# A Mamba scan and router kernel: the weighted input formed on TensorE, the output copy on ScalarE

## The chip, the cores and the metric

The kernel runs on one Trainium2 chip with 8 cores. One launch is timed; the time is the device time of the slowest core in microseconds (us). Core c works on batch c >> 1 and on one half (2048) of the 4096 channels; nothing is exchanged between cores. Time before: 1629.99 us, the median of three runs (1629.6 to 1631.57).

## What is computed

```python
xn = layernorm(x)                            # (4, 2048, 4096), no scale or shift
# attention part (selective scan), D_INNER 4096, 16 states, rank 128
xp = xn @ x_proj_w.T                         # dt_in (128), B (16), C (16)
dt = softplus(dt_in @ dt_proj_w.T + dt_proj_b)
h_t = exp(dt_t * A) * h_(t-1) + dt_t * B_t * xn_t   # per channel and state
y = sum_n h_t[n] * C_t[n] + D * xn
# router part, 64 experts, top 8
scores = softmax(xn @ router_weight.T + router_bias)
w_dense = scores, kept for the 8 largest of a token
out = x + y + xn * w_sum + w_dense @ expert_bias
```

x itself is mean + xn / rstd, so the output is a scan result, plus D * xn, plus xn times one weight of the token (w_sum + 1 / rstd), plus a product of [w_dense, mean] with [expert_bias, 1].

## The kernel before

**Tiling.** Tokens go in 4 blocks of 512 (k), each 4 tiles of 128 (r = 4k + c). Channels go in 16 groups of 128 (dc). A group step g = 16k + dc has 8 pairs of states (j), so the main loop has 512 steps q = 8g + j. In a step:
- ScalarE makes exp(dt * A) for two states (`act_exp`, L676), 128x512 each.
- TensorE makes the scan's input dt * B * x for the next step by products of transposed u with diagonals of B (`pe_b`, L460), into one of two PSUM tiles `be`.
- VectorE runs two scans of 512 (`dve_scan`, L799) into `hE`, a ring of 3.
- GpSimd multiplies both by C (`pool_c`, L881) into `hC`, a ring of 5.
- TensorE adds the result of two steps earlier (LAG = 2) to the output tile `acc` with identity products (`pe_s`, L489), on four 64x64 tiles of the array: `ch` is the half of the rows, `h` the half of the columns.

**Per group.** At j = 0 of `pe_s` the sum begins with the bias mix (L475) and the D term (L481). GpSimd makes u = dt * xn (`pool_u`, L868) at j = 2 and the weighted input w * xn (`pool_f`, L892) at j = 6 from rows `xnp` and broadcast weights `wsb` that DMAs bring. VectorE adds `acc` and the weighted input (`dve_fin`, L806) between two scans two steps after the group's end, and SyncE stores the result. The dt product is at j = 1 of TensorE's program, the transposes of u at j = 4; both, and all other small products, share one PSUM bank `scr`, whose order of use `scratch_order` fixes.

**The next block's inputs.** While block k runs, the four tiles of block k + 1 are prepared. `slots(q)` gives each tile c a phase ph = s - 27c (s is the step in the block): statistics on VectorE at ph 0 to 7 (`dve_bn`, L742, one 512-column piece a step), normalization on ScalarE at 10 to 19 (`act_norm`), transposes and projections on TensorE at 12 to 30, with copies on ScalarE (`act_ev`) and spills of normalized columns to the tensor `xns` by SyncE (`sp_spill`), then the router: `act_xp`, `pe_xt2`, `dve_mx` at 33, `act_sm` and `act_mean` at 35, `dve_w` at 35, `pe_wt` at 36, `act_wt` at 38, and DMAs `sp_bc`, `sp_wr`, `sp_ws`. In the last group of a block ScalarE builds the diagonals of B for the next (`act_diag`, L637).

**The router tail on VectorE** (`dve_w`, L757 to L767): reciprocal, a masked multiply-add of the 128x64 scores e (L763), reciprocal, a [128,1] multiply-add (L766) and a 128x64 multiply (L767) into `wdt`.

**Order.** Every engine's program is written by hand in one order with semaphore waits; nothing is reordered by a planner. The first block's inputs are made in a prologue, where `xt_of(2)` lies in the space of `bd` and `xt_of(3)` in that of `crep`. All DMAs are issued by SyncE on one queue, in the order of `sync_program`.

Of the kernel before, what the change touches and what calls it, by code (L numbers as in the profile page):

```python
# [23 lines left out]
HT = TB // 2  # L24

# [4 lines left out]
def scratch_order():  # L30
# [12 lines left out]
    for q in range(NQ):  # L43
# [6 lines left out]
        if k + 1 < NK:  # L50
            for c in range(NTT):
# [5 lines left out]
                if ph == 36:  # L57
                    add(("wt", r))
# [16 lines left out]
def build_program():  # L75
# [13 lines left out]
    d_xn = nc.dram_tensor("xns", [DH, S], F32)  # L89

# [36 lines left out]
    xnp = sb("xnp", [128, 2 * TB])  # L127
    xnt = sb("xnt", [128, 2 * TB])
    wsb = sb("wsb", [128, 2 * HT])
# [26 lines left out]
    l_ws = (sem("l_ws0"), sem("l_ws1"))  # L156
    l_xp = (sem("l_xp0"), sem("l_xp1"))
# [9 lines left out]
    a_ev0, a_set, a_e1 = sem("a_ev0"), sem("a_set"), sem("a_e1")  # L167
    a_md, a_ml = sem("a_md"), sem("a_ml")

    v_sc, v_fin, v_mx, v_w = sem("v_sc"), sem("v_fin"), sem("v_mx"), sem("v_w")  # L170
# [3 lines left out]
    g_set, g_w, g_c, g_u, g_f = sem("g_set"), sem("g_w"), sem("g_c"), sem("g_u"), sem("g_f")  # L174
# [36 lines left out]

    def pair(t):
        return t.rearrange("p (h t) -> p h t", h=2)
# [10 lines left out]
    def sp_x(r):  # L224
        if r >= NTT:
            if r - NTT < 2:
                SY.wait_ge(p_tr0, 8 * (r - NTT + 1))
            else:
                SY.wait_ge(p_scr, filled(("tr", r - 2, 7)))
        SY.dma_start(xt_of(r), d_x[r * 128 : (r + 1) * 128, :]).then_inc(l_x[r & 3], 16)  # L230
# [15 lines left out]

    def sp_bc(r):
# [11 lines left out]
    def sp_ws(k):  # L259
        SY.wait_ge(l_wr[0], 32 * (k + 1))  # L260
        SY.wait_ge(l_wr[1], 32 * (k + 1))
        if k >= 2:
            SY.wait_ge(g_f, (k - 1) * NDC)
# [15 lines left out]
    def sp_xn(g):  # L279
# [5 lines left out]
        if g >= 2:  # L285
            SY.wait_ge(g_u, g - 1)
            SY.wait_ge(p_s, (g - 2) * NJ + 1)
# [3 lines left out]
    def sp_xp(g):  # L291
        k, dc = divmod(g, NDC)
        if g >= 2:
            SY.wait_ge(g_f, g - 1)
        for h in (0, 1):
            SY.dma_start(pair(half(xnp, g & 1)[h * 64 : h * 64 + 64, :]),
                         bass.AP(d_xn, dc * 128 * S + k * TB + h * HT,
                                 [[S, 64], [64 * S, 2], [1, HT]])).then_inc(l_xp[g & 1], 16)

    def sp_out(g):  # L300
        k, dc = divmod(g, NDC)
        SY.wait_ge(v_fin, g + 1)
# [4 lines left out]
    def sync_program():  # L307
# [10 lines left out]
        for r in range(NTT):  # L318
# [4 lines left out]
            if r == 1:  # L323
                SY.dma_start(crep[:, 0:DH], d_dtw[:, :]).then_inc(l_dw, 16)
                SY.dma_start(crep[0:NE, DH : 2 * DH], d_eb[:, :]).then_inc(l_dw, 16)
            if r == 2:
# [7 lines left out]
        SY.wait_ge(p_tr0, 8 * NTT)  # L334
        sp_reload(0, 0)
        sp_wr(NTT - 1)
        sp_reload(0, 1)
        sp_xp(0)
# [624 lines left out]
```

## Time and profile before

The profiled execution took 1632.59 us, of which the span from the first to the last instruction of the slowest core (core 4) is 1630.9 us. The eight cores' spans are 1624.4 to 1630.9 us and their mean granted TensorE clock is 0.966 to 0.970.

| | busy us | share of the span | instructions |
|---|---|---|---|
| TensorE products | 1374.3 | 84% | 18512 |
| VectorE | 1420.1 | 87% | 1401 |
| ScalarE | 1071.4 | 66% | 2330 |
| GpSimd | 1366.7 | 84% | 651 |

The largest lines are the scans (1241.7 us, 1024 of 1263 ns), the C products (1203.3 us, 512 of 2373 ns), the exponentials (674.3 us), the input products (610.8 us) and the sums (566.5 us). DMA moved 126.90 MB.

How to read it: busy time of an engine is the union of its instructions. TensorE's products are pipelined, so their mean duration is a latency and not a pace. A row of a timeline has start, duration, engine, line, operation, written and read tiles, and how many instructions are merged in it; what stands in brackets is the idle time ahead of it and who ended it.

### The profile page before, as it was taken

How to read it: one execution, taken by the hardware profiler on the slowest of the kernel's cores; microseconds unless marked ns; L12 is line 12 of the kernel's file. 1: busy time of each engine (PE TensorE's matmuls, PEld its weight loads, DVE VectorE, ACT ScalarE, POOL GpSimd, SP SyncE). 2: the span in 40 equal slices, each digit the busy share in tenths (PEclk: the TensorE clock that was granted, in tenths of full speed). 3: DMA queues.
4: the chain of work that ended last, by engine and by line, in shares of the span. 5: the costliest groups of instructions: out<-in, count | busy, mean ns of one | idle time of the engine just before them, and what ended most of it. 6: DMA issues, size and time to landing. Idle time of an engine off the chain costs nothing.

```text
span 1630.9 us, 50484 instructions; the slowest of 8 cores (1624.4 to 1630.9 us)
## 1 busy us (share of the span) xinstructions
PE 1374.3 (84%) x18512; PEld 959.6 (59%) x18576; DVE 1420.1 (87%) x1401; ACT 1071.4 (66%) x2330; POOL 1366.7 (84%) x651
## 2 busy tenths in 40 slices
PE   0557989898987899989897898989899788888887
PEld 0445656565665666656565565656566566666664
DVE  4558898989898999989888989898989899999997
ACT  2555767676777767676768676767676855555553
POOL 1017988797988988888898898979798899999998
PEclk9879999999999999999999999999999999999999
DMA  7665322222225322323234322222121411111110
GB/s 250 160 156 148 79 67 66 73 60 86 60 86 140 65 83 52 99 47 92 54 95 105 74 60 80 59 86 61 41 60 32 143 41 41 41 41 41 40 35 15
DMA packets 124036, 126.90 MB, mean 78 GB/s; under 512 B 75346, under 2 KB 108754, under 8 KB 121554
## 3 DMA queue, kind: packets, MB, share of 16 engines
q1 hardware_dynamic: 123794, 123.66, 29.3%
q8 instruction: 153, 2.51, 0.7%
q14 instruction: 89, 0.73, 0.2%
HBM read 89.80 MB, written 33.82 MB: 76 GB/s over the span
## 4 chain that ended last, share of the span: by engine, by line
PE 43%; issue 17%; ACT 14%; DVE 12%; POOL 7%; DMA 3%; another core or an unknown queue 1%; SPq 1%; ACTq 0%; POOLq 0%; DVEq 0%
PE be L460 17%; PE acc L489 15%; DVE ring L799 8%; ACT ring L676 6%; POOL ring L881 6%; PE scr L390 3%; PE fpj L410 3%; ACT bd L637 3%; DVE bns L742 2%; DMA xt_sb<-x 2%; PE acc L481 2%; PE scr L440 1%; POOL us L868 1%; PE acc L475 1%
## 5 line engine op out<-in xcount | busy, mean ns | idle before, releaser
L799 DVE TENSOR_TENSOR_SCAN ring<-ring,hst,be 128x512 f32<-128x512 f32 x1024 | 1241.7, 1263 | 136.3 <-PE be L460 64.8
L881 POOL TENSOR_TENSOR ring<-ring,crep 128x1024 f32<-128x1024 f32 x512 | 1203.3, 2373 | 154.3 <-DVE ring L799 151.0
L676 ACT ACTIVATE ring<-dts,a_neg 128x512 f32<-128x512 f32 x1024 | 674.3, 711 | 52.0 <-DVE ring L799 51.8
L460 PE MATMUL be<-bd,uts 64*128 64x128 f32 x8192 | 610.8, 290 | 73.5 <-DVE ring L799 65.7
L460 PEld LDWEIGHTS be<-bd,uts 64*128 64x128 f32 x8192 | 513.9, 192 | 205.5 <-issue 204.7
L489 PE MATMUL acc<-ring,idf 64*64 64x256 f32 x8192 | 566.5, 392 | 36.1 <-POOL ring L881 30.0
L489 PEld LDWEIGHTS acc<-ring,idf 64*64 64x64 f32 x8192 | 280.2, 134 | 166.6 <-issue 57.6
L410 PE MATMUL fpj<-wcat,xn 128*128 128x224 bf16 x512 | 90.6, 271 | 43.3 <-ACT stg L573 34.8
L568 ACT ACTIVATE xn<-scr 128x512 bf16<-128x512 f32 x96 | 57.1, 594 | 104.1 <-PE fpj L410 94.4
L868 POOL TENSOR_TENSOR us<-dts,xnt 128x512 f32<-128x512 f32 x64 | 82.5, 1288 | 38.0 <-ACT dts L649 30.4
L661 ACT ACTIVATE hst<-ring 128x2 f32<-128x2 f32 x384 | 75.7, 197 | 54.0 <-DVE ring L799 53.9
L646 ACT ACTIVATE dts<-scr,bvec_sb 128x512 f32<-128x512 f32 x64 | 43.9, 686 | 96.5 <-remote 95.8
L655 ACT ACTIVATE uts<-scr 128x512 f32<-128x512 f32 x64 | 38.1, 595 | 100.6 <-PE scr L440 100.6
L410 PEld LDWEIGHTS fpj<-wcat,xn 128*128 128x128 bf16 x512 | 43.5, 101 | 82.7 <-issue 78.5
L742 DVE BATCH_NORM_STATS2 bns<-xt_sb 128x6 f32<-128x512 f32 x112 | 73.9, 670 | 17.1 <-DMA xt_sb<-x 17.1
L390 PE MATMUL scr<-idf,xt_sb 128*128 128x128 f32 x384 | 62.4, 285 | 26.4 <-ACT dts L646 15.7
L892 POOL TENSOR_TENSOR f<-wsb,xnp 128x512 f32<-128x512 f32 x64 | 81.9, 1279 | 0.0
L390 PEld LDWEIGHTS scr<-idf,xt_sb 128*128 128x128 f32 x384 | 40.3, 141 | 56.0 <-issue 56.0
L555 ACT ACTIVATE xt_sb<-xt_sb,mom 128x1024 f32<-128x1024 f32 x56 | 68.6, 1230 | 0.1
L637 ACT ACTIVATE bd<-id,bnat 128x64 f32<-128x64 f32 x192 | 48.3, 342 | 6.5 <-PE be L460 6.5
L806 DVE TENSOR_TENSOR f<-acc,f 128x512 f32<-128x512 f32 x64 | 43.0, 672 | 7.0 <-PE acc L489 6.2
L440 PE MATMUL scr<-idf,us 128*128 128x128 f32 x256 | 42.8, 291 | 7.2 <-POOL us L868 6.3
(78 smaller groups left out, 480.3 us busy)
## 6 DMA issues: line engine op xcount, KB each, us to landing
xt_sb<-x SPq DMA_DIRECT2D x14, 2048.0 KB, 10.6
xns<-stg SPq DMA_DIRECT2D x128, 128.0 KB, 2.6
xnt<-xns SPq DMA_DIRECT2D x64, 256.0 KB, 3.6
crep<-bcs SPq DMA_DIRECT2D x32, 512.0 KB, 4.9
xnp<-xns SPq DMA_DIRECT2D x128, 128.0 KB, 3.1
out<-f SPq DMA_DIRECT2D x128, 128.0 KB, 2.6
ring<-wcat SPq DMA_DIRECT2D x4, 896.0 KB, 15.9
bd<-x SPq DMA_DIRECT2D x1, 2048.0 KB, 30.7
```

What stands on the lines that cost most here:

```text
L390: ti = T.transpose(out[:, m * 128 : (m + 1) * 128], xt_of(r)[:, (4 * i + m) * 128 : (4 * i + m + 1) * 128], idf[:])
L410: mi = T.matmul(fpj[:, 0:224], half(xn16, i & 1)[:, m * 128 : (m + 1) * 128], wc3[:, dc, :], start=(dc == 0), stop=False, skip_group_check ...
L460: mi = T.matmul(be[q & 1][:, h * 512 + c * 128 : h * 512 + (c + 1) * 128], half(uts, g & 1)[h * 64 : h * 64 + 64, c * 128 : (c + 1) * 128] ...
L489: mi = T.matmul(acc[h * 64 : h * 64 + 64, ch * 512 : ch * 512 + HT], idf[ch * 64 : ch * 64 + 64, ch * 64 : ch * 64 + 64], half(hC[q % 5], ...
L637: ai = A.activation(diag_of(j, c).rearrange("p (t n) -> p n t", n=2)[:, i, :], id64[:], AF.Copy, bias=0.0, scale=bnat[:, col : col + 1])
L661: A.activation(hst[:, dc * N + 2 * j : dc * N + 2 * j + 2], pair(hE[q % 3])[:, :, TB - 1], AF.Copy, bias=0.0, scale=1.0).then_inc(a_he, 1)
L676: A.activation(half(aE[q % 3], i), half(dts, g & 1), AF.Exp, bias=0.0, scale=a_neg[:, n : n + 1]).then_inc(a_ex, 1)
L742: vi = V.bn_stats(bns[:, m * 6 : m * 6 + 6], xt_of(r)[:, m * 512 : (m + 1) * 512])
L799: V.tensor_tensor_scan(half(hE[q % 3], i), half(aE[q % 3], i), be[q & 1].rearrange("p (t n) -> p n t", n=2)[:, i, :], hst[:, n : n + 1], O ...
L868: G.tensor_tensor(half(us, g & 1).rearrange("p (c h t) -> p h c t", c=NTT, h=2), half(dts, g & 1).rearrange("p (h c t) -> p h c t", c=NTT, ...
L881: G.tensor_tensor(hC[q % 5], hE[q % 3], crep[:, j * 1024 : (j + 1) * 1024], Op.mult).then_inc(g_c, 1)
L892: G.tensor_tensor(pair(half(f1, g & 1)), wsb[:, (k & 1) * HT : (k & 1) * HT + HT].unsqueeze(1).to_broadcast([128, 2, HT]), pair(half(xnp, ...
```

## The change

It takes the product of weights and rows from GpSimd and the output sum from VectorE. Normalized rows are stored to a new tensor `xts` by token (`sp_ts`), and come back per group as `xtk`: 64 tokens on the partitions, 64 channels in a piece of 256 bytes (`sp_xk`, in place of `sp_xp`). Once per block GpSimd multiplies an identity with the broadcast weights into eight 64x64 diagonals for each half of the partitions (`pool_d`, 128x512, in place of 16 `pool_f`). At j = 5 TensorE adds 32 products of `xtk` with those diagonals to `acc`; the D term moves to j = 4. The sums of two states can now be issued apart, and `sums_on` spreads those at a group's start: none in one step, three halves in each of the next two. `dve_fin` becomes a copy on ScalarE (`act_fin`, at j = 4 of the next group), and the store moves from j = 4 to j = 6. In the router tail the [128,1] multiply-add and the 128x64 multiply move to ScalarE (`act_w`, ph 37), `dve_w` goes to ph 36, `act_mean` to 24, `pe_wt` to 39, `act_wt` to 41 and the DMAs behind them by three.

```diff
+DJ = 4
+FJ = 5
...
+    def sums_on(q):
+        m = q - LAG
+        if m % NJ == 0 and 0 < m < NQ:
+            return []
+        if m % NJ == 1 and m > 1:
+            return [(m - 1, 0), (m - 1, 1), (m, 0)]
+        if m % NJ == 2 and m > 2:
+            return [(m - 1, 1), (m, 0), (m, 1)]
+        return [(m, 0), (m, 1)]
...
+    def sp_ts(r):
+        SY.wait_ge(a_n, 4 * r + 2)
+        SY.dma_start(d_xt[r * 128 : (r + 1) * 128, :], xt_of(r)[:, 0:DH]).then_inc(l_ts[r & 1], 16)
...
-        for h in (0, 1):
-            SY.dma_start(wsb[h * 64 : h * 64 + 64, (k & 1) * HT : (k & 1) * HT + HT],
-                         bass.AP(d_ws, k * TB + h * HT, [[0, 64], [1, HT]])).then_inc(l_ws[k & 1], 16)
+        if k:
+            SY.wait_ge(g_d, k)
+        SY.dma_start(wsb[:], bass.AP(d_ws, k * TB, [[0, 128], [1, TB]])).then_inc(l_ws, 16)
...
+    def sp_xk(g):
...
         if g >= 2:
-            SY.wait_ge(g_f, g - 1)
...
+            SY.wait_ge(p_s, (g - 2) * NJ + FJ + 1)
+        for ch in (0, 1):
+            SY.dma_start(half(xtk, g & 1)[ch * 64 : ch * 64 + 64, :].rearrange("p (e d) -> p e d", e=8),
+                         bass.AP(d_xt, k * TB * DH + dc * 128 + ch * 64,
+                                 [[DH, 64], [64 * DH, 8], [1, 64]])).then_inc(l_xk[g & 1], 16)
...
         SY.wait_ge(p_tr0, 8 * NTT)
+        SY.wait_ge(l_ts[1], 32)
         sp_reload(0, 0)
...
+        if j == FJ and i == 0:
+            T.wait_ge(l_xk[g & 1], 32 * (g // 2 + 1))
+            T.wait_ge(g_d, k + 1)
+            for c in range(NTT):
+                for ch in (0, 1):
+                    for h in (0, 1):
+                        T.matmul(acc[h * 64 : h * 64 + 64, ch * 512 + c * 64 : ch * 512 + c * 64 + 64],
+                                 half(xtk, g & 1)[ch * 64 : ch * 64 + 64,
+                                                  (2 * c + h) * 64 : (2 * c + h) * 64 + 64],
+                                 half(wdg, k & 1)[ch * 64 : ch * 64 + 64,
+                                                  h * HT + c * 64 : h * HT + c * 64 + 64],
+                                 start=False, stop=False)
...
+    def act_w(r):
+        A.wait_ge(v_w, r + 1)
+        A.activation(wdt[:, 0:NE], e64[:], AF.Copy, bias=0.0, scale=smx[:, 11:12])
+        A.activation(wdt[:, 96:97], smx[:, 10:11], AF.Identity, bias=smx[:, 12:13],
+                     scale=smx[:, 11:12]).then_inc(a_w, 1)
...
+    def act_fin(g):
+        A.wait_ge(p_s, (g + 1) * NJ)
+        if g >= 2:
+            A.wait_ge(l_out[g & 1], 32 * (g // 2))
+        A.activation(pair(half(f1, g & 1)), pair(acc[:])[:, :, 0:HT], AF.Copy,
+                     bias=0.0, scale=1.0).then_inc(a_fin, 1)
...
-        V.reciprocal(smx[:, 11:12], smx[:, 9:10]).then_inc(v_loc, 1)
-        V.scalar_tensor_tensor(e64[:], lg, smx[:, 7:8], e64[:], Op.is_ge, Op.mult).then_inc(v_loc, 1)
-        V.reciprocal(smx[:, 12:13], mo(r, 5)).then_inc(v_loc, 1)
-        V.wait_ge(v_loc, 4 * r + 4)
-        V.scalar_tensor_tensor(wdt[:, 96:97], smx[:, 10:11], smx[:, 11:12], smx[:, 12:13], Op.mult, Op.add)
-        V.tensor_scalar(wdt[:, 0:NE], e64[:], smx[:, 11:12], None, Op.mult).then_inc(v_w, 1)
+        V.reciprocal(smx[:, 11:12], smx[:, 9:10])
+        V.reciprocal(smx[:, 12:13], mo(r, 5))
+        V.scalar_tensor_tensor(e64[:], lg, smx[:, 7:8], e64[:], Op.is_ge, Op.mult).then_inc(v_w, 1)
...
+    def pool_d(k):
+        G.wait_ge(l_ws, 16 * (k + 1))
+        if k >= 2:
+            G.wait_ge(p_s, ((k - 1) * NDC - 1) * NJ + FJ + 1)
+        G.tensor_tensor(half(wdg, k & 1).rearrange("p (e t) -> p e t", e=8),
+                        id64[:].unsqueeze(1).to_broadcast([128, 8, 64]),
+                        wsb.rearrange("p (e t) -> p e t", e=8), Op.mult).then_inc(g_d, 1)
```

## Rows read from the trace of the kernel before

**Rows 1.** Busy by stretch: start:end, us, busy of the engines (instructions), clock, DMA share, GB/s.
```profile
508.62:897.81 389.19, 343.11 (x4632) 236.44 (x4647) 350.34 (x336) 276.29 (x637) 339.55 (x161) 0.97 0.31 77
...
1286.70:1630.90 344.20, 299.12 (x4358) 211.29 (x4370) 317.32 (x273) 191.72 (x302) 337.26 (x160) 0.99 0.16 40
```

**Rows 2.** The same view for five single groups: TensorE, its loads, VectorE, ScalarE, GpSimd.
```profile
554.65:578.40 23.75, 22.70 (x312) 15.63 (x309) 19.99 (x17) 17.41 (x36) 21.66 (x12) 1.00 0.30 68
...
601.76:627.22 25.46, 20.01 (x270) 13.97 (x272) 24.76 (x30) 18.39 (x45) 20.43 (x11) 0.93 0.13 33
...
674.52:702.14 27.62, 20.80 (x287) 13.91 (x284) 27.31 (x32) 17.36 (x46) 21.53 (x11) 0.99 0.34 81
...
871.12:897.81 26.69, 19.54 (x286) 13.75 (x285) 20.07 (x18) 26.57 (x88) 23.32 (x13) 1.00 0.63 146
1347.54:1368.60 21.06, 18.72 (x276) 13.29 (x280) 19.86 (x19) 12.15 (x19) 21.06 (x11) 1.00 0.16 40
```

**Rows 3.** Groups of instructions by line and shape: busy us, mean ns, idle before.
```profile
L799 DVE TENSOR_TENSOR_SCAN ring<-ring,hst,be 128x512 f32<-128x512 f32 x1024 | 1241.7, 1263 | 136.3 <-PE be L460 64.8 <-ACT hst L661 29.2 <-ACT ring L676 21.8
...
L460 PE MATMUL be<-bd,uts 64*128 64x128 f32 x8192 | 610.8, 290 | 73.5 <-DVE ring L799 65.7 <-issue 5.8 <-DVE bd L784 0.9
...
L460 PEld LDWEIGHTS be<-bd,uts 64*128 64x128 f32 x8192 | 513.9, 192 | 205.5 <-issue 204.7
L489 PEld LDWEIGHTS acc<-ring,idf 64*64 64x64 f32 x8192 | 280.2, 134 | 166.6 <-issue 57.6
...
L806 DVE TENSOR_TENSOR f<-acc,f 128x512 f32<-128x512 f32 x64 | 43.0, 672 | 7.0 <-PE acc L489 6.2
...
L655 ACT ACTIVATE uts<-scr 128x512 f32<-128x512 f32 x64 | 38.1, 595 | 100.6 <-PE scr L440 100.6
```

**Rows 4.** Timeline of the last stage, TensorE and GpSimd.
```profile
1349.53 1.31 POOL L892 TENSOR_TENSOR f<-wsb,xnp 128x512 f32<-128x512 f32 x1
1350.76 9.37 POOL L881 TENSOR_TENSOR ring<-ring,crep 128x1024 f32<-128x1024 f32 x4
...
1354.64 1.16 PE L460 MATMUL be<-bd,uts 64*128 64x128 f32 x16 [0.25 <-issue]
...
1357.53 1.16 PE L460 MATMUL be<-bd,uts 64*128 64x128 f32 x16
1358.62 1.09 PE L489 MATMUL acc<-ring,idf 64*64 64x256 f32 x16
1359.64 0.60 PE L460 MATMUL be<-bd,uts 64*128 64x128 f32 x6
```

**Rows 5.** Timeline cut to 1358.60 to 1358.66, the start of a sum.
```profile
1358.62 0.45 PE L489 MATMUL acc<-ring,idf 64*64 64x256 f32 x4
...
1358.62 0.15 PEld L489 LDWEIGHTS acc<-ring,idf 64*64 64x64 f32 x4
```

**Rows 6.** Timeline of a router tail, VectorE and GpSimd.
```profile
614.48 0.39 DVE L763 SCALAR_TENSOR_TENSOR e<-xpn,smx,e 128x64 f32<-128x64 f32 x1
...
615.05 2.09 DVE L766 SCALAR_TENSOR_TENSOR wdt<-smx 128x1 f32<-128x1 f32 x1
...
617.23 1.27 DVE L799 TENSOR_TENSOR_SCAN ring<-ring,hst,be 128x512 f32<-128x512 f32 x1
...
614.76 2.37 POOL L881 TENSOR_TENSOR ring<-ring,crep 128x1024 f32<-128x1024 f32 x1
```

**Rows 7.** Waits of the whole span: waited for, us in total, times, longest.
```profile
PE acc L475 <- DVE f L806: 21.8, 18, 3.3
```

**Rows 8.** Prologue: DMA issues of the page, timeline, and a piece of the chain.
```profile
xt_sb<-x SPq DMA_DIRECT2D x14, 2048.0 KB, 10.6
...
81.97 0.48 SPq L230 DMA_DIRECT2D xt_sb<-x  x1
...
94.84 0.60 ACT L573 ACTIVATE stg<-be 128x512 f32<-128x512 f32 x1 [4.50 <-DMA xns<-stg]
...
119.19 13.82 DMA xnt<-xns
```

More of the change, by code:

```diff
@@ L229, in sp_x @@
                 SY.wait_ge(p_scr, filled(("tr", r - 2, 7)))
+            SY.wait_ge(l_ts[r & 1], 16 * (r // 2 if r >= 6 else 1))
         SY.dma_start(xt_of(r), d_x[r * 128 : (r + 1) * 128, :]).then_inc(l_x[r & 3], 16)
@@ L346, in sync_program @@
             if j == 1 and g + 1 < NG:
-                sp_xp(g + 1)
-            if j == 4 and g >= 1:
+                sp_xk(g + 1)
+            if j == 6 and g >= 1:
                 sp_out(g - 1)
@@ L360, in sync_program @@
                     sp_bc(r)
-                if ph == 40:
+                if ph == 43:
                     sp_wr(r)
-                if ph == 41 and r % NTT == NTT - 1:
+                if ph == 44 and r % NTT == NTT - 1:
                     sp_ws(r // NTT)
@@ L463, in pe_b, with pe_s @@
         mi.then_inc(p_b, 1)
-    def pe_s(q):
+    def pe_s(q, i):
         g, j = divmod(q, NJ)
         k, dc = divmod(g, NDC)
-        if j == 0:
+        if j == 0 and i == 0:
             if g >= 1:
-                T.wait_ge(v_fin, g)
+                T.wait_ge(a_fin, g)
             for ch in (0, 1):
@@ L477, in pe_s @@
                              half(wd16, k & 1)[:, h * HT : (h + 1) * HT], start=True, stop=False)
+        if j == DJ and i == 0:
             T.wait_ge(l_xn[g & 1], 16 * (g // 2 + 1))
@@ L522, in tensor_program @@
             if q >= LAG:
-                pe_s(q - LAG)
+                for m, i in sums_on(q):
+                    pe_s(m, i)
             if j == 1 and g + 1 < NG:
@@ L534, in tensor_program @@
                     pe_xt2(r)
-                if ph == 36:
+                if ph == 39:
                     pe_wt(r)
-        for q in range(NQ - LAG, NQ):
-            pe_s(q)
+        for q in range(NQ, NQ + LAG):
+            for m, i in sums_on(q):
+                pe_s(m, i)
     def act_chain(r):
@@ L691, in scalar_program @@
             for p in range(4):
+                if r >= 1 and p == 3:
+                    act_w(r - 1)
                 act_ev(r, 2 * p)
@@ L705, in scalar_program @@
         act_mean(NTT - 1)
+        act_w(NTT - 1)
         act_wt(NTT - 1)
@@ L714, in scalar_program @@
                 act_dt(g + 1)
+            if j == 4 and g >= 1:
+                act_fin(g - 1)
             if j == 6 and g + 1 < NG:
@@ L727, in scalar_program @@
                     act_xp(r)
+                if ph == 24:
+                    act_mean(r)
                 if ph == 35:
@@ L730, in scalar_program @@
                     act_sm(r)
-                    act_mean(r)
-                if ph == 38:
+                if ph == 37:
+                    act_w(r)
+                if ph == 41:
                     act_wt(r)
+        act_fin(NG - 1)
     def dve_bn(r, m):
@@ L801, in dve_scan @@
                              hst[:, n : n + 1], Op.mult, Op.add).then_inc(v_sc, 1)
-    def dve_fin(g):
-        V.wait_ge(p_s, (g + 1) * NJ)
-        V.wait_ge(g_f, g + 1)
-        V.tensor_tensor(pair(half(f1, g & 1)), pair(acc[:])[:, :, 0:HT], pair(half(f1, g & 1)),
-                        Op.add).then_inc(v_fin, 1)
     def vector_program():
@@ L848, in vector_program @@
             dve_scan(q, 0)
-            if j == LAG and g >= 1:
-                dve_fin(g - 1)
             dve_scan(q, 1)
@@ L911, in gpsimd_program @@
                 pool_u(g + 1)
-            if j == 6:
-                pool_f(g)
+            if j == 1 and g % NDC == 0:
+                pool_d(g // NDC)
     sync_program()
```

79 lines of the change are left out of this document (35 added, 44 removed).

## The prediction

> **What bounds the kernel now.** I read the busy time of the engines by stretch first [rows 1]. The program has a prologue (until the first scan), three middle stages of 16 channel groups (the second is shown, 389 us; the other two look alike) and a last stage of 344 us. In the last stage the reader is to see GpSimd at 337 of 344 us with nothing else that high. In the middle stages no engine is full: VectorE 350, TensorE 343 and GpSimd 340 of 389 us. There a mean hides who is late, so I cut them at the first scan of each group [rows 2]. Then the picture is sharp, and it repeats from stage to stage: seven of the 16 groups are like the one at 554.65, where TensorE is busy 22.70 of 23.75 us; the four that carry a router tail, as those at 601.76 and 674.52, have VectorE at 24.76 of 25.46 and 27.31 of 27.62; one (871.12) is ScalarE's, 26.57 of 26.69, because it builds the diagonals of the next block. The other four are mixed. So an edit that takes work from VectorE and gives it to TensorE pays in some groups and costs in others, and the sum has to be made by group.
>
> **Last stage.** Its period is 21.06 us [rows 2]. GpSimd runs eight C products and two 512-column products: four C products take 9.37 us, and the weighted input product moves the next one by 1.23 us (1349.53 to 1350.76) [rows 4]. Eight C products and two of those come to the period, so GpSimd is back to back. The change removes one: 21.06 - 1.23 = 19.8 us. VectorE needs 16 scans; their mean is 1263 ns with overlap, about 1.20 us from start to start (VectorE is busy 19.86 in the period with an output sum of 0.67 [rows 2, 3]), so 19.2 us. TensorE is the question. Its pure pace is visible where it catches up: input products at 1357.53 and 1359.64, 2.11 us for one step (input products 1.16, sums 1.09, overlapping) [rows 4]. Eight steps are 16.9; the group start with bias and D terms makes 2.89 of one (1354.64 to 1357.53), +0.78; the transposes of u and the dt product are an estimated 1.0, what is then left of the 18.72 that TensorE is busy in the group [rows 2]. That is 18.7 us, 2.3 below the period.
>
> **What the new products cost TensorE.** The change adds 32 products of a 64x64 diagonal block, 64 columns each, on the same four tiles of the array as the sums. In columns that is 32 x 64 = 2048, just what the eight products of one sum (256 columns each) take, and that is 1.09 us with its tail, 0.86 without. In instructions it is four times as many, since each f32 product is two loads and two products: 64 pairs where a sum has 16. No row shows a pair of 64 columns. From below: 0.86, the columns. From above: 64 pairs at the 0.068 us of a pair in the sums (1.09 / 16) is 4.4 us, if what paces the sums were handing out instructions. I take 0.95. The row nearest to it is the narrow slice at the start of a sum: four loads and four products begin within it, and the four loads together last 0.15 us where a single one is 0.134 [rows 3, 5]; so pairs can leave some 10 ns apart and four loads run side by side. The loads of 128 columns are 192 ns, those of 64 columns 134 ns [rows 3]: 0.055 us per 64 columns, as long as the products themselves take for 64 f32 columns (1.16 us less one product's 0.29 over eight steps of 128 columns is 0.11). So 16 steps of about 0.055 to 0.06 us. Against it one can say that loads and products of one tile might alternate: 0.11 us a step and 1.8 us in all. The input products speak against that: eight steps with a load of 0.11 and a product of 0.11 each take 1.16 us, and would take 2.0 if they alternated.
> The Trainium skill, page "TensorE: Matmul & The Clock Gate", section on packing small matmuls, has this other rule: a weight load overlaps a running product only when it is for another row group. By it the new block would cost the 1.8 us; the measured input products do not follow it, which leaves it a rival.
>
> With 0.95 and one switch of tile shape fewer (one step of eight now has no sums; 0.1 us), TensorE's group is 18.7 + 0.95 - 0.1 = 19.55. All three engines now lie between 19.2 and 19.8. The steps are uneven: with the order of the diff they are about 2.1, 2.4, 1.0, 2.9, 3.3, 2.1, 2.5, 3.0 us. VectorE tolerates a lag of some 1.3 us (a step of two scans, 2.4, less the 1.1 of the input products), and after the two heavy ones in a row and the last the lag is up to 1.6. I add 0.2 for this: 20.0 us a group, 1.05 less. The first group of the stage is already short, so 15 x 1.05 = 16 us saved.
>
> **Middle stages, VectorE's side.** The output sum (672 ns, 0.6 from start to start) leaves VectorE [rows 3]. Of the router tail two operations leave. The one to see is the [128,1] multiply-add, 2.09 us for one column; it ends at 617.14, when GpSimd's C product that had begun ahead of it ends (614.76 + 2.37 = 617.13) [rows 6]. The 64-column product behind it goes too. From the masked multiply-add for e (614.48) to the next scan (617.23) it is 2.75 us now. That multiply-add stays; it took 0.39, and the C product began 0.28 after it. In the new order it comes behind both reciprocals and so an estimated 0.05 to 0.1 us later. I take it that it still slips in ahead: the tail shrinks to about 0.45 us. The bounds are 0.25 saved (it takes over the wait, and only the 64-column product is gone) and 2.7 (all of it).
> The Trainium skill, page "SBUF — State Buffer", section on the two separate sides, says that the port pair shared by VectorE and GpSimd is an exclusive lock for a whole instruction and that two SBUF inputs of VectorE need it; the row agrees (2.09 us up to GpSimd's end), and by the rule the remaining multiply-add is exposed to the same lock.
>
> **Middle stages, by group** (one stage). Seven TensorE-bound groups: +0.95 - 0.1 = +0.85 each, +5.9. Four groups with a router tail: VectorE drops 2.95, but TensorE's idle time (5.4 us at 601.76, but part of it in the chain through the shared scr bank) allows less in two of them: -2.8, -3.2, -2.8, -2.0, together -10.8. The four mixed ones: -1.0 in all, since TensorE takes over after a few tenths. ScalarE's group: it gains the output copy, 0.6 us (no row of this copy exists; ScalarE's 512-column copy of the u transposes out of PSUM has a mean of 595 ns [rows 3], VectorE's sum had 672; those are the bounds): +0.65. ScalarE's new wait for the router tail sits in its queue ahead of a normalization and the next exponentials in three tails, for which VectorE waits 0.3 each: +1.0. TensorE's wait for the output sum (21.8 us in all, 18 times [rows 7]) goes with it and is in those numbers; the copy on ScalarE is issued more than one step before TensorE needs it. A stage: -4.3, three stages -13 us.
>
> **Prologue.** New are four copies of normalized rows to memory, 1 MB each, on the same queue; 2 MB of x takes 10.6 us, so 5 us each [rows 8]. That of tile 2 is issued at 82 us just ahead of x of tile 4, and the spills behind that load already hold ScalarE up until 94.84 (4.50 us). So +4.5. The reload of C waits for tile 3's copy, which is issued some 9 us ahead of it behind the last spills: covered if it lands in 5. From the reloads of C on the queue is full, and GpSimd's second u product waits for its rows, which take 13.82 us from 119.19; the wider weights (256 KB instead of 128) and 256-byte pieces of the token rows come ahead of it, +1.5. Together +6 (bounds 2 and 14). Later copies (one in 27 steps, 5 us of DMA time) and the 64 token-row loads have whole groups of slack, at a DMA share of 0.31; nothing.
>
> **Sum.** -16 - 13 + 6 = -23 us. The profiled run took 1632.6 (span 1630.9 and 1.7 around it), so 1609.6; the median of the runs is 2.6 below that run, so **1607 us**.
>
> **Rivals.** (1) Loads and products alternate, or pairs are handed out slower: the block costs 1.8 us instead of 0.95. Then each TensorE-bound group has +0.85 more and one of the mixed ones becomes TensorE's: 3 x 8 x 0.85 = +20, and the last stage goes to about 20.75 a group, +11: 1638 us, slower than before. It decides from about 1.55 us a block: with 0.6 more, 24 groups at 0.6 and 15 at 0.55 eat the 23. For: no row has such short products; against: the input products. (2) The e multiply-add inherits the wait for GpSimd: 1.75 x 12 = +21, 1628 us, about no change. For: 2.09 us in all 12 tails of the loop; against: it would start before the C product. (3) The heavy steps in a row and the ScalarE copy are late for TensorE at group starts, 0.4 us a group over 60 groups spread over both kinds: +12 to +24, 1619 to 1631. (4) Lags and idle time of TensorE shrink more than I count, or the prologue costs nothing: 1590 to 1596. (5) The waits for the output sum only change their name, VectorE's freed time is idle time, and nothing is gained outside the last stage: -16 + 6 + 1, about 1620.
>
> **Chances.** Forecast (1596 to 1619) 0.50; rival 1 0.14 (all slower); rival 2 0.13 (0.03 faster, 0.07 within 0.2%, 0.03 slower, as its 21 us come out); rivals 3 and 5 0.13 (0.12 faster, 0.01 within); rival 4 0.10. Two tenths of a per cent (3 us) is about what a measurement of this kernel tells from no change. Faster: 0.50 + 0.10 + 0.12 + 0.03 = 0.75; within: 0.07 + 0.01 = 0.08; slower: 0.14 + 0.03 = 0.17. The range that leaves out two in ten runs from 1592 to 1635, into rival 1.
>
> **What the profile after would show.** Right: last-stage groups near 20.0 us with no engine over 98%; the new products' line near 1 us of busy time a group (64 us in all), with steps of 0.06; VectorE's router multiply-add at 0.3 to 0.4 us; groups like 554.65 near 24.6 us and like 674.52 near 24.5; first scan near 119 us. Wrong: busy time of the new line over 100 us, a multiply-add of 2 us on VectorE, TensorE waiting for ScalarE's copy at group starts, or a first scan beyond 128 us.

## The result: 1652.6 us, slower, and the profile after

The changed kernel takes 1652.57 us (median; 1648.21 to 1655.68), the kernel before 1630.78 in the runs beside it: a ratio of 1.0124 with a 95% interval of 1.0085 to 1.0163. It is slower. The forecast was 1607 and faster, the range ended at 1635: the prediction was wrong in sign and in range. Some executions fall in a slower state at a lower clock; ratios and intervals here and below are of the others alone, and the medians below hold at most one such execution each, which moves none of them by more than 1 us.

Busy time by stretch of the profiled execution (span 1653.9 us; columns as in [rows 1]): the first two middle stages, three single groups of the second, its last one, the last stage, and one group of that.

```profile
117.67:523.88 406.21, 359.91 (x5135) 250.60 (x5134) 330.54 (x313) 282.85 (x655) 320.32 (x145) 0.94 0.34 97
523.88:921.54 397.66, 353.52 (x5158) 245.93 (x5156) 330.61 (x313) 284.87 (x661) 322.13 (x146) 0.97 0.32 88
569.61:595.21 25.60, 23.22 (x352) 16.22 (x345) 19.46 (x17) 17.66 (x37) 20.47 (x10) 1.00 0.42 117
715.61:743.82 28.21, 22.91 (x302) 15.94 (x298) 19.28 (x18) 20.57 (x43) 20.46 (x10) 0.88 0.16 38
890.83:921.54 30.71, 25.18 (x330) 17.46 (x324) 19.61 (x17) 28.12 (x93) 20.81 (x11) 0.78 0.49 145
1322.36:1653.90 331.54, 305.94 (x4885) 215.49 (x4881) 304.88 (x256) 198.51 (x319) 320.46 (x145) 0.99 0.17 42
1362.09:1382.30 20.21, 19.05 (x321) 13.46 (x316) 19.07 (x18) 12.53 (x20) 20.21 (x10) 1.00 0.17 43
```

The work did leave its engines as planned: VectorE is at 330.6 us in a middle stage where it was at 350.3, GpSimd at 322.1 where it was at 339.6 [rows 1]. And the stage got longer, 397.7 us for 389.2. The group 569.61 is the same one as 554.65 in [rows 2], which I had called TensorE's. TensorE's busy time in it grew by 0.52 us (22.70 to 23.22), as a cheap block of products should make it; the group grew by 1.85 (23.75 to 25.60). So 1.3 us of new **idle** time of TensorE is in it. Split at the first scan, by stage, in us:

| | before | after | forecast | measured |
|---|---|---|---|---|
| prologue | 114.7 | 117.7 | +6 | +3.0 |
| middle stages | 393.9, 389.2, 388.9 | 406.2, 397.7, 400.8 | -13 | +32.7 |
| last stage to the last instruction of an engine | 340.8 | 328.1 | -16 | -12.7 |

These add up to the spans' difference of 23.0 us. All of the miss is in the middle stages. What TensorE and the scans wait for there is in the waits of the whole span (total us, times, longest):

```profile
DVE ring L864 <- PE be L489: 156.7, 140, 4.1
...
PE acc L504 <- ACT f L713: 48.1, 54, 2.8
...
ACT wdt L668 <- DVE e L832: 21.8, 12, 2.8
...
PE scr L420 <- ACT bc L679: 17.9, 9, 3.7
...
PE scr L462 <- ACT bc L679: 9.5, 3, 3.2
```

The scans waited 64.8 us for TensorE's input products before [rows 3]; now it is 156.7. TensorE in turn waits 48.1 us for ScalarE's output copy, where it had waited 21.8 for VectorE's sum [rows 7], and 27.4 us for ScalarE's two copies of the router weights out of the shared bank `scr` (line 679). Both are seen in the timeline. First the copy, in the group start of a middle stage (start, duration, engine, line, operation):

```profile
551.56 1.09 PE L530 MATMUL acc<-ring,idf 64*64 64x256 f32 x16
...
553.13 0.69 ACT L697 ACTIVATE dts<-scr,bvec_sb 128x512 f32<-128x512 f32 x1 [0.35 <-PE scr L462]
553.91 0.63 ACT L700 ACTIVATE dts<-dts 128x512 f32<-128x512 f32 x1
...
554.55 1.32 ACT L735 ACTIVATE ring<-dts,a_neg 128x512 f32<-128x512 f32 x2
...
555.77 0.57 ACT L713 ACTIVATE f<-acc 128x512 f32<-128x512 f32 x1
...
556.49 0.41 PE L504 MATMUL acc<-wd,eb 67*64 67x256 bf16 x4 [0.17 <-ACT f L713]
```

The last sum of the old group ends at 552.65. The copy could run then; it starts 3.1 us later, since ahead of it in ScalarE's program stand the two halves of softplus, the copy of the state (L720) and two exponentials. TensorE had nothing to add in the step in between, by the new `sums_on`, and still came to its bias product 0.17 us before the copy was done. That is a mild case. The second sight is the group 715.61, 4 us longer than the same one before:

```profile
722.25 0.35 PE L457 MATMUL scr<-idf,wdt 128*97 128x128 f32 x1
722.70 1.23 ACT L599 ACTIVATE xt_sb<-xt_sb,mom 128x1024 f32<-128x1024 f32 x1
...
723.93 1.32 ACT L735 ACTIVATE ring<-dts,a_neg 128x512 f32<-128x512 f32 x2
725.16 0.58 ACT L713 ACTIVATE f<-acc 128x512 f32<-128x512 f32 x1
725.63 0.26 ACT L677 ACTIVATE wd<-scr 67x128 bf16<-67x128 f32 x1
...
725.90 0.27 ACT L679 ACTIVATE bc<-scr 1x128 f32<-1x128 f32 x1
...
726.32 1.08 PE L420 MATMUL scr<-idf,xt_sb 128*128 128x128 f32 x4 [3.71 <-ACT bc L679]
...
727.33 2.08 PE L489 MATMUL be<-bd,uts 64*128 64x128 f32 x16
...
729.67 2.45 DVE L864 TENSOR_TENSOR_SCAN ring<-ring,hst,be 128x512 f32<-128x512 f32 x2 [3.97 <-PE be L489]
```

TensorE writes the transposed router weights into `scr` at 722.25 (step 39 of the tile). The next use of that bank is the next tile's transposes (L420), in the same step. Before TensorE can write them, ScalarE must have drained the weights, which it does behind a normalization, two exponentials and now the output copy. TensorE stands 3.71 us, everything behind the transposes stands with it, and VectorE stands 3.97. And it comes back with a **lower clock**: the 16 input products at 727.33 take 2.08 us where they take 1.16 elsewhere. The granted clock of this stretch is 0.50, the lower of the two levels (1.2 GHz). Over the whole group that is nothing new: it is at 0.88 now, and the same group before was at 0.87, after two waits of TensorE of 1.82 us each. So its 4 us are idle time, not clock:

```profile
702.14:726.20 24.06, 22.69 (x280) 16.06 (x285) 19.93 (x18) 16.80 (x34) 20.34 (x10) 0.87 0.23 52
```

In the group 890.83 the clock is new: 0.78, where it was 1.00 [rows 2].

### The profile page after: what moved, and what is told of

Read it like the earlier page. It is cut to its first block, busy times and chain, and to the rows that moved or that the text cites. A ratio compares the mean times of both kernels' runs of the same rounds, so it can differ in the third digit from the quotient of the medians.

```text
span 1653.9 us, 55133 instructions; the slowest of 8 cores (1638.4 to 1653.9 us)
## 1 busy us (share of the span) xinstructions
PE 1425.6 (86%) x20624; PEld 1000.4 (60%) x20624; DVE 1347.7 (81%) x1305; ACT 1105.4 (67%) x2426; POOL 1297.6 (78%) x591
## 4 chain that ended last, share of the span: by engine, by line
PE 60%; ACT 15%; DVE 10%; issue 9%; DMA 3%; SPq 1%; ACTq 0%; DVEq 0%; POOLq 0%; POOL 0%
PE acc L530 24%; PE be L489 22%; DVE ring L864 8%; ACT ring L735 6%; PE scr L420 3%; PE fpj L440 3%; ACT bd L688 2%; PE scr L469 2%; PE acc L511 2%; DVE bns L810 2%; ACT dts L697 2%; ACT f L713 2%; PE acc L521 2%; DMA xt_sb<-x 2%; PE acc L504 1%
## 5 line engine op out<-in xcount | busy, mean ns | idle before, releaser
L864 DVE TENSOR_TENSOR_SCAN ring<-ring,hst,be 128x512 f32<-128x512 f32 x1024 | 1236.2, 1262 | 231.9 <-PE be L489 156.7
L530 PE MATMUL acc<-ring,idf 64*64 64x256 f32 x8192 | 558.3, 394 | 1.9 <-POOL ring L938 1.8
L420 PE MATMUL scr<-idf,xt_sb 128*128 128x128 f32 x384 | 64.2, 291 | 40.5 <-ACT bc L679 17.9
L720 ACT ACTIVATE hst<-ring 128x2 f32<-128x2 f32 x384 | 75.1, 196 | 26.9 <-DVE ring L864 26.7
L420 PEld LDWEIGHTS scr<-idf,xt_sb 128*128 128x128 f32 x384 | 41.7, 144 | 70.3 <-issue 69.2
L504 PE MATMUL acc<-wd,eb 67*64 67x256 bf16 x256 | 28.6, 301 | 48.1 <-ACT f L713 48.1
L469 PE MATMUL scr<-idf,us 128*128 128x128 f32 x256 | 42.8, 291 | 6.4 <-POOL us L925 5.5
L504 PEld LDWEIGHTS acc<-wd,eb 67*64 67x64 bf16 x256 | 11.0, 112 | 59.0 <-issue 58.6
```

The costliest lines, as they stand in the source:

```text
L420: ti = T.transpose(out[:, m * 128 : (m + 1) * 128], xt_of(r)[:, (4 * i + m) * 128 : (4 * i + m + 1) * 128], idf[:])
L469: ti = T.transpose(scr[:, c * 128 : (c + 1) * 128], half(us, g & 1)[:, c * 128 : (c + 1) * 128], idf[:])
L530: mi = T.matmul(acc[h * 64 : h * 64 + 64, ch * 512 : ch * 512 + HT], idf[ch * 64 : ch * 64 + 64, ch * 64 : ch * 64 + 64], half(hC[q % 5], ...
L864: V.tensor_tensor_scan(half(hE[q % 3], i), half(aE[q % 3], i), be[q & 1].rearrange("p (t n) -> p n t", n=2)[:, i, :], hst[:, n : n + 1], O ...
```

## Experiments

All times below are medians. The kernel before took 1632.14 us beside the first four kernels, 1631.76 beside "The copy first, alone" and the last three, and 1632.18 beside the others.

### The copy back on VectorE

```diff
-                act_fin(g - 1)
...
+    def dve_fin(g):
...
+        V.tensor_copy(pair(half(f1, g & 1)), pair(acc[:])[:, :, 0:HT]).then_inc(a_fin, 1)
...
+            if j == LAG and g >= 1:
+                dve_fin(g - 1)
```

> The changed kernel, with the output copy on VectorE (between the two scans of step j = 2 of the next group, as the old output sum was) instead of on ScalarE. Theory A (TensorE is late at group starts because ScalarE's copy stands behind exponentials, normalizations and transposed copies: 48.1 us of waits, 54 times): the wait at the bias products falls to 10 us or less, and the time by 12 to 20 us, to 1632 to 1640. Theory B (the hold of the scr bank by the router's transpose costs the most, 27 us of waits in 12 places): that wait stays at 27 us and the time falls by less than 8 us. Theory C (the new products' TensorE time is what costs): no change beyond 3 us, since VectorE has idle time and TensorE's work is the same.

1627.35 us, ratio 0.9967 (0.9955 to 0.9979): 25 us less than the changed kernel, and now faster than before. That is more than the 12 to 20 us expected. TensorE's wait for the output copy is gone. The copy's being on ScalarE is one cause, though it isn't yet told whether the engine or the place in its program is at fault. The waits for the weight copies stay (17.3 us in 9 and 9.5 in 3).

### The router transpose back by two steps

`pe_wt` goes from step 39 of its tile to 37 and `act_wt` from 41 to 39.

```diff
-                if ph == 39:
+                if ph == 37:
...
-                if ph == 41:
+                if ph == 39:
```

> The changed kernel, with the router's transpose on TensorE at phase 37 instead of 39 and its copy on ScalarE at 39 instead of 41, so that three steps lie again between the transpose and the next tile's first transposes through the same bank. Theory B: the waits of the transposes and of the dt product for that copy (17.9 and 9.5 us) go to under 5 us, groups like the one at 715.61 (28.21 us) come down by 3 to 4 us, and the time falls by 15 to 20 us, to about 1634. Theory A: less than 8 us. Theory C: no change. A new wait of TensorE for ScalarE's part of the tail may appear at phase 37, up to 1 us in each of 12 tails.

1639.31 us, ratio 1.005 (1.0034 to 1.0066), 13 us less, where 15 to 20 were expected. The waits show both that this cause is real and that the other one stands by itself:

```profile
PE acc L504 <- ACT f L713: 58.8, 57, 5.1
...
PE scr L469 <- ACT bc L679: 1.0, 1, 1.0
PE scr L462 <- ACT bc L679: 0.8, 2, 0.4
```

The waits for the weight copies are down from 27.4 to 0.8 us (the single one at L469 stands in both kernels); the one for the output copy rose from 48.1 to 58.8.

### Both

The two edits above together.

> Both edits. If the two waits are the whole of what the forecast missed, the time falls to about 1607 to 1618. If the new products' TensorE time is the cause, it stays above 1640.

1608.27 us, ratio 0.9859 (0.9837 to 0.9881). With the two causes taken away, the rest of the change gives about what I had forecast for the whole (1607). That the two numbers are so near is in part luck: here VectorE makes the copy, which the forecast had taken from it, and a block of products costs half of what the forecast had (below). Its stages are 389.5, 382.4, 384.2 us, its last stage 326.5 and its prologue 118.5.

### The products left out

The 32 products per group are not made in either kernel below, so the weighted input is missing from the output. The first is the changed kernel without them, the second the kernel of the last experiment without them.

```diff
-            for c in range(NTT):
-                for ch in (0, 1):
-                    for h in (0, 1):
-                        T.matmul(acc[h * 64 : h * 64 + 64, ch * 512 + c * 64 : ch * 512 + c * 64 + 64],
...
-                                 start=False, stop=False)
```

> The changed kernel without the 32 products of the weighted input (that term is left out of the output); everything else, its loads too, stays. It measures what the products cost in place. By the forecast 0.95 us in each TensorE-bound group: 7 or 8 groups of each middle stage, 20 to 24 us, and nothing or up to 0.4 us a group in the last stage: 1622 to 1632. If the products are all that costs (theory C) it is faster than the kernel before: 1600 to 1612. If A and B carry the loss: 1630 to 1640.

1637.55 us, ratio 1.003 (1.0019 to 1.0041): the changed kernel is still slower than before with no products at all. What they cost (15 us, about what the forecast had counted for them) is not what made it slower than forecast. With the price of one block, measured below as 0.47 us and not 1.8, that takes away rival 1.

> The kernel with both repairs, without the 32 products (the weighted input is left out of the output). By 0.47 us a block: -10 in the middle stages and -3 to -5 in the last, where GpSimd is at 19.8 us a group: 1593 to 1597. By 0.95 us a block: 1582 to 1587. The last stage shows what bounds it when TensorE is relieved.

1596.86 us, ratio 0.9789 (0.977 to 0.9809): 11 us less than with them.

### The products twice

The loop over the 32 products stands twice; the weighted input is added twice.

> The kernel with both repairs, with the 32 products issued twice in a row (the weighted input is then added twice; the output is not the reference's). It doubles the disputed cost. The trace of the changed kernel has nine steps of 58 ns per block of 32 products, one pair of load and product each: 0.47 us more a block, so 21 TensorE-bound groups x 0.47 = +10 in the middle, and up to +5 in the last stage: 1618 to 1624. By the forecast's own 0.95 us a block it would be +20 and +10: 1635 or more.

1633.71 us, ratio 1.0018 (0.9991 to 1.0045), 25 us more than with one block and 10 more than expected, but the step per group is even. The group that answers to 569.61, with two blocks (first) and with none (second):

```profile
563.64:588.27 24.63, 23.70 (x385) 16.70 (x378) 19.96 (x18) 17.24 (x36) 20.46 (x10) 1.00 0.44 120
```
```profile
555.51:579.21 23.70, 22.77 (x313) 15.76 (x309) 19.91 (x18) 17.19 (x36) 20.48 (x10) 1.00 0.46 126
```

With one block it is 24.16 us. So a block costs 0.47 us of period and the same of TensorE's busy time (0.93 for two), at 1.00 of the clock. The medians differ by 11 us for the first block and 25 for the second. By group the steps are alike: nearly always the same nine groups of a middle stage grow by 0.45 to 0.49 us, whether it is the first block or the second. In the last stage a group grows by 0.21 us with the first (19.94 to 20.15) and by 0.47 with the second (20.62), so only the second costs its full price there. These add up to some 16 and 20 us. The rest lies in single groups, as one of 27.73 us at a clock of 0.88 with two blocks, 21.72 at 1.00 with one; what brings it about is open.

### The copy on ScalarE, but first in its step, with the transpose back

```diff
+            if j == 4 and g >= 1:
+                act_fin(g - 1)
...
-            if j == 4 and g >= 1:
-                act_fin(g - 1)
```

> The kernel with the router transpose at phase 37 (1639.3 us) and the output copy still on ScalarE, but ahead of the two exponentials of its step instead of behind them, 1.4 us earlier in ScalarE's queue. Theory A1 (the copy is late only by its place behind the exponentials): TensorE's wait for it falls to under 10 us and the time to 1610 to 1620. Theory A2 (ScalarE as a whole has lost its lead: it waits for VectorE's part of the router tail and for TensorE's projections with the copy queued behind them, and the copy's 0.6 us delays the exponentials VectorE needs): the wait falls by less than half and the time stays above 1628.

1600.18 us, ratio 0.9809 (0.9794 to 0.9825), better than either theory had it: 39 us less than with the transpose back alone, and 8 less than with the copy on VectorE. The wait is 16.0 us in place of 58.8:

```profile
PE acc L504 <- ACT f L713: 16.0, 15, 3.7
```

It was not ScalarE that was wrong, it was the place behind two exponentials. In the last stage it gives a group of 19.84 us, GpSimd at 19.84 busy, my first term:

```profile
553.78:578.06 24.28, 23.06 (x351) 16.21 (x345) 19.57 (x16) 17.67 (x37) 20.41 (x10) 1.00 0.46 124
...
1314.71:1334.55 19.84, 18.80 (x320) 13.51 (x315) 19.13 (x16) 12.53 (x20) 19.84 (x10) 1.00 0.18 42
```

### The copy first, alone

> The changed kernel with one edit: ScalarE's output copy stands ahead of the two exponentials of its step instead of behind them; the router transpose stays where the change put it (step 39). Theory (two separate causes: the late copy and the bank held over the step): the copy costs about 25 to 35 us of its own, so 1620 to 1630, and TensorE's wait for the copy falls from 48 us to under 20 while its wait for ScalarE's weight copies (18 + 9.5 us) stays or grows. Rival (both waits are one lateness of TensorE and hide each other): about 1640, and the idle time moves to the wait for the weight copies.

1618.65 us, ratio 0.9915 (0.9891 to 0.9938), 34 us less than the changed kernel.

```profile
PE scr L420 <- ACT bc L679: 17.9, 9, 3.7
PE acc L504 <- ACT f L713: 10.4, 12, 2.3
PE scr L462 <- ACT bc L679: 9.5, 3, 3.2
```

The wait for the copy fell from 48.1 to 10.4 us, and those for the weight copies stayed to the tenth. The two causes are separate: 34 and 13 us alone, 52 together; the changed kernel's own interval is 6 us to each side, so nothing is to be read into the 5 us between.

### The router tail back on VectorE

The kernel of 1608.3 us, and VectorE's part of the tail as it was before, at step 35 (the [128,1] multiply-add and the 128x64 multiply on VectorE); the transpose stays at step 37.

```diff
-        A.activation(wdt[:, 0:NE], e64[:], AF.Copy, bias=0.0, scale=smx[:, 11:12])
-        A.activation(wdt[:, 96:97], smx[:, 10:11], AF.Identity, bias=smx[:, 12:13],
-                     scale=smx[:, 11:12]).then_inc(a_w, 1)
...
+        V.scalar_tensor_tensor(wdt[:, 96:97], smx[:, 10:11], smx[:, 11:12], smx[:, 12:13], Op.mult, Op.add)
+        V.tensor_scalar(wdt[:, 0:NE], e64[:], smx[:, 11:12], None, Op.mult).then_inc(v_w, 1)
```

> The kernel with both repairs (1608.3 us), with the whole router tail back on VectorE, in its old order and phase. So of the change only the weighted input on TensorE (and the spreading of the sums) is left. By the forecast's working the tail costs VectorE 2.4 us more in 12 groups, most of it in groups where VectorE is the bound: 1622 to 1632. If ScalarE's wait for VectorE's half of the tail costs as much as that saves: 1604 to 1612.

1638.69 us, ratio 1.0045 (1.003 to 1.006): 30 us more, above both ranges expected. The largest gain of the change is in this small part. Without it, and with VectorE making the copy, what is left of the change is 7 us slower than the kernel before. The multiply-add takes 2 us again in all 12 tails of the loop, up to the end of GpSimd's product (626.67 + 2.37 = 629.04; 626.98 + 2.07 = 629.05):

```profile
626.67 2.37 POOL L937 TENSOR_TENSOR ring<-ring,crep 128x1024 f32<-128x1024 f32 x1
...
626.98 2.07 DVE L821 SCALAR_TENSOR_TENSOR wdt<-smx 128x1 f32<-128x1 f32 x1
```

### VectorE's half of the tail one step earlier

To the kernel of 1600.2 us: `dve_w` at step 35 in place of 36, so that ScalarE does not come to `act_w` ahead of it.

```diff
-                if ph == 36:
+                if ph == 35:
```

> Router transpose at step 37 and ScalarE's copy first, as in the 1600.2 us kernel, and VectorE's half of the router tail one step earlier (step 35 instead of 36). Theory: ScalarE's waits for VectorE's e (some 22 us in 12 tails) push its next exponentials back, and VectorE's scans inherit part of it in four groups a stage; with the earlier step this goes: 1590 to 1597. Rival (the wait is idle time of ScalarE that nothing needs, since TensorE or GpSimd is late in those groups anyway): 1599 to 1602, no difference.

1590.93 us, ratio 0.9729 (0.9672 to 0.9785), 9 us less. The wait goes from 24.3 us to this:

```profile
ACT wdt L668 <- DVE e L832: 2.5, 6, 0.5
```

The middle stages are 386.0, 381.4 and 379.6 us for 388.1, 383.5 and 383.6, 8 us in all; the last stage, which has no tails, is the same within a microsecond (322.6 for 321.7).

### The output copy of one group in 16 on VectorE

The kernel before this one, but in the group in which ScalarE makes the diagonals, three times in the kernel, VectorE makes the copy.

```diff
+    def on_dve(g):
+        return (g + 1) % NDC == NDC - 1 and g + 2 < NG
...
-            if j == 4 and g >= 1:
+            if j == 4 and g >= 1 and not on_dve(g - 1):
...
+            if j == LAG and g >= 1 and on_dve(g - 1):
+                dve_fin(g - 1)
```

> The kernel before this one, and in the one group in 16 in which ScalarE builds the diagonals (the longest, 29.2 us) the output copy is made by VectorE. Theory (that group is ScalarE's, so every ScalarE instruction in it is on the path): 0.7 to 1 us off each of about 4 groups plus what the copy's place behind the diagonals cost TensorE, 3 to 6 us in all. Rival (the group is long because TensorE waits for the diagonals themselves): no difference within 1.5 us.

1588.47 us, ratio 0.9722 (0.9667 to 0.9777). In time it can't be told from the one before. In the profile that group went from 29.09 to 27.77 us (by 0.7 and 0.8 us in the other two stages):

```profile
854.75:882.52 27.77, 22.10 (x343) 15.15 (x337) 20.18 (x19) 27.62 (x92) 20.96 (x11) 0.94 0.56 167
```

ScalarE is busy 27.62 of 27.77 us, so this group is now its own again, as in [rows 2] (26.57 of 26.69).

### The bank used beside the sums

The last kernel again, with the dt product (j = 1) ahead of the sums and the u transposes (j = 4) between the two half sums.

```diff
-            if q >= LAG:
-                for m, i in sums_on(q):
-                    pe_s(m, i)
             if j == 1 and g + 1 < NG:
                 pe_dt(g + 1)
-            if j == 4 and g + 1 < NG:
+            if q >= LAG:
+                for n, (m, i) in enumerate(sums_on(q)):
+                    pe_s(m, i)
+                    if n == 0 and j == 4 and g + 1 < NG:
+                        pe_ut(g + 1)
+            elif j == 4 and g + 1 < NG:
                 pe_ut(g + 1)
```

> The kernel before this one, and TensorE makes the u transposes of the next group between the two half sums of step 4 and not behind both, and the dt product is ahead of the sums, so that ScalarE's copies out of the shared bank run beside sums. Theory (TensorE-bound groups hold about 0.9 us of idle time a group in waits for that bank): 7 groups a stage and most of the mixed ones lose 0.4 to 0.9 us: 10 to 20 us in all. Rival (the idle time moves to the input products, which wait for the u rows or for ScalarE's exponentials): within 3 us.

1572.41 us, ratio 0.9632 (0.9587 to 0.9676), 16 us less again, and 3.7% less than the kernel before. The group of 569.61, and the same stage:

```profile
545.65:569.32 23.67, 23.13 (x352) 16.09 (x346) 19.46 (x16) 17.57 (x37) 20.49 (x10) 1.00 0.44 121
...
500.92:871.78 370.86, 347.01 (x5144) 240.13 (x5159) 330.80 (x313) 284.55 (x660) 322.11 (x146) 0.99 0.34 94
```

TensorE's busy time in the group is what it was (23.13 and 23.07); its idle time fell from 1.22 to 0.54 us. Its waits for ScalarE to drain the bank of the dt product and of the u transposes went from 33.0 us (30 times) to 1.4 (3 times) in the whole span, since half sums now stand between one write and the next. The largest of them, in the kernel before this one and in this one:

```profile
PE scr L424 <- ACT dts L701: 15.7, 12, 1.3
...
PE scr L424 <- ACT dts L703: 1.4, 3, 0.5
```

In their place stand 13.8 us of short gaps, up to 0.25 us, ahead of the sums.

## Why the prediction was wrong

**The step that failed** is the sentence "the copy on ScalarE is issued more than one step before TensorE needs it". It counted in steps of the hand-written order and took ScalarE's step for empty. From the trace of before the queue could be read: ScalarE makes two exponentials (1.32 us) in every step, and at group starts softplus (1.3), often a normalization (1.23) as well. The trace after has the copy 3.1 us behind the sum's end in a mild case. TensorE waits 54 times, 48.1 us; moving the copy by one place in its step is worth 34 us (39 with the transpose back). The prediction had named TensorE waiting for this copy as a sign of being wrong. Rival 3 had this mechanism, with 12 to 24 us over both its parts: right place, too small.

**The step that was missing** is a price for `pe_wt` at 39 in place of 36. The prediction listed the move's engine times and never asked which queue or bank the operation passes. At step 39 of a tile the next tile begins its own transposes (27 steps later in numbering, phase 12), in the same bank, in the same step. It cost 13 us alone, and no rival had it. The order of use of `scr` stands in `scratch_order`, so it was to be had.

**Undersized: ScalarE's new wait for VectorE's e**, "+1.0" a stage. It was 12 waits and 21.8 us; taking the wait out in the repaired kernel gave 8 us of middle stages, so some 2.7 a stage.

**What the waits do to the clock** had no term. Where TensorE stood for 3.7 us its next products took 2.08 us in place of 1.16. TensorE's busy time in the three middle stages grew from 1030.0 to 1071.1 us. The products are 22.6 of that (48 groups at 0.47); 18.5 are left. The granted clocks of the stages went from 0.96, 0.97 and 0.97 to 0.94, 0.97 and 0.96. The part that was not granted, times the length of the stage, is an estimated 39 us before and 52 after, so most of the 18.5 us is the same work at the lower clock. In the last experiment the second stage's mean is 0.99.

**The new products: right in pace, wrong in count.** I took 0.95 us, for 64 pairs of load and product in 16 steps of 0.055 to 0.06. There are 32 pairs a group:

```profile
L521 PE MATMUL acc<-wdg,xtk 64*64 64x64 f32 x2048 | 44.4, 224 | 0.0
...
L521 PEld LDWEIGHTS acc<-wdg,xtk 64*64 64x64 f32 x2048 | 35.8, 134 | 7.8
```

2048 in 64 groups is 32 in a group, eight steps of four, and 0.47 us over eight is 0.058 us a step. "Each f32 product is two loads and two products" holds for the sums and the input products; it does not for these. The term was twice too large, to my advantage: with it right the forecast would have been lower still. By the experiments nine groups of a middle stage carry it, where the prediction had seven and some of the mixed ones. Rival 1, 1.8 us a block, is out by a factor of nearly four.

**The e multiply-add** was forecast to slip in ahead of GpSimd's product. Its durations in the 12 tails are 0.26 to 0.77 us and none is near 2. But it isn't quite ahead of it. The tail at 885:

```profile
881.23 7.00 POOL L938 TENSOR_TENSOR ring<-ring,crep 128x1024 f32<-128x1024 f32 x3
...
885.12 0.14 DVE L830 RECIPROCAL smx<-smx 128x1 f32<-128x1 f32 x1
...
885.24 0.77 DVE L832 SCALAR_TENSOR_TENSOR e<-xpn,smx,e 128x64 f32<-128x64 f32 x1
```

The second of GpSimd's three products runs from 883.57 to 885.92. The multiply-add begins within it and ends 0.09 us after it; the tail at 1286.95 is like it (0.76 us). In the other ten tails GpSimd's product has at most 0.32 us left when the multiply-add begins, so the price is small. The Trainium skill, page "SBUF — State Buffer", section on the two separate sides, says that a VectorE operation with two SBUF inputs and a GpSimd operation that reads SBUF exclude each other: whichever starts first holds the shared ports for its whole instruction. The 0.77 us and the 2.07 us above agree. From there the tail's saving is about what I gave it: -10.8 us a stage were forecast for the tail and the output sum together, and putting the tail back cost 30 in three stages. Rival 2 did not occur.

**Last stage.** 20.21 us a group, forecast 20.0: -12.7 for -16. The 14 groups behind the first give 9.1 of the 12.7, one of them being 1.9 us longer at a clock of 0.92. The last group gives 3.8 (27.52 to 23.70), for which the sum had no term, so the stage's total is nearer to the forecast than its working deserves. The excess in a group is the late copy again, 0.59 us of waiting in a group:

```profile
1371.31 0.41 PE L504 MATMUL acc<-wd,eb 67*64 67x256 bf16 x4 [0.59 <-ACT f L713]
1371.65 1.53 PE L530 MATMUL acc<-ring,idf 64*64 64x256 f32 x24
```

With the copy first it is 19.84, GpSimd's 19.8 of the working; the 0.2 added for uneven steps was the late copy's, not the steps'. TensorE's 19.05 us busy is 0.5 under the 19.55 of the working, as the block is.

**Prologue.** +3.0 for +6; over the other kernels with the same prologue it lay between +2.9 and +7.9, so the profile of one run does not pin it.

Rival 4 (1590 to 1596) did not occur. Nor did rival 5, by which nothing is gained outside the last stage: with the two causes gone the middle stages are 389.5, 382.4 and 384.2 us, 15.9 less than before where I had 13.

**What stays open.** The gain of the diagonal group's copy on VectorE is seen in that group only; the medians can't tell it. A second bank in place of `scr`, which would take the order of its users out of the question, was not tried.

## What to carry to other kernels

An operation that moves to an engine with time to spare also moves into a queue: read from the trace what stands ahead of it in that engine's program at that step, and how long after its input it would start, before any of its busy time is counted. For each operation that is moved by some steps, look up who uses the same buffer next and whether that is now in the same step. And when a group grows by more than its busiest engine's busy time, as 1.85 against 0.52 here, look for waits first; what they hide was worth 44 us here. Placing alone turned a loss of 1.2% into a gain of 1.9%, and with further moves (and three output copies on VectorE) into one of 3.7%.

## What the hardware showed that I had not expected

**One pair for a product of 64 f32 columns.** The eight f32 products of 256 columns of a step's sums have 16 pairs of load and product in the trace, the eight of an input step the same; the new block of 32 products of 64 columns has 32, and its steps are 0.058 us long.

**Loads run beside products of the same tiles.** The start of a block, cut to 0.07 us:

```profile
1361.78 0.21 PEld L521 LDWEIGHTS acc<-wdg,xtk 64*64 64x64 f32 x8
1361.79 0.29 PE L521 MATMUL acc<-wdg,xtk 64*64 64x64 f32 x4
```

Eight loads begin while only the first four products have begun, and these are in flight 0.27 us each by the trace, so the second load of each tile runs beside the first product of that tile. The Trainium skill, page "TensorE: Matmul & The Clock Gate", section on packing small matmuls, says in one place that a load overlaps a running product only for another row group, and in another that a load for the background weight buffer is pulled ahead as well. This case's trace differs from the first and leaves room for the second, and its numbers decide: 0.47 us a block, where a load of 0.055 and a product of 0.055 in turn, over eight steps, would be an estimated 0.88.

**Idle time costs twice.** After TensorE's stand of 3.17 us at the start of the diagonal group the granted clock was 0.50 in both stretches shown: the next 32 input products took 3.79 us, and 24 products of a sum 2.84 where 24 take 1.53 in the row at 1371.65:

```profile
899.38 0.59 PE L462 MATMUL scr<-xp,dtw 128*128 128x512 bf16 x1 [3.17 <-ACT bc L679]
899.89 3.79 PE L489 MATMUL be<-bd,uts 64*128 64x128 f32 x32
...
906.04 0.64 PE L504 MATMUL acc<-wd,eb 67*64 67x256 bf16 x4 [2.36 <-ACT f L713]
906.61 2.84 PE L530 MATMUL acc<-ring,idf 64*64 64x256 f32 x24
```

In that group both waits come one after the other, and it is the longest of the stage, 30.71 us.
